# State-space layer: a Silu that waits for a tile's first sum only, some steps in another place, and the input products of two of sixteen states on GpSimd

**Profile.** One profiled execution on the slowest core, in us unless ns is written; L12 is line 12 of the kernel. 1 busy time (PEld: TensorE's weight loads), 2 busy tenths in 40 slices (PEclk: granted clock), 3 DMA queues, 4 the chain that ended last, 5 costly groups with the idle time before them and its releaser, 6 DMA issues.

```text
span 13713.1 us, 161052 instructions
## 1 busy us (share of the span) xinstructions
PE 12193.3 (89%) x34109; PEld 4484.8 (33%) x34285; DVE 10302.8 (75%) x13211; ACT 7816.4 (57%) x12823; POOL 7304.6 (53%) x5412
## 2 busy tenths in 40 slices
PE   4989999898999988888888888888888888888888
PEld 1333333333333333333333333333333333333333
DVE  6454545545454368988898898889888889889888
ACT  1333333333333357766677677777777777766776
POOL 6030311303030047777777777777777777777777
PEclk9989999898999989999999999999999999999999
DMA  2010010101000023333333333333333333333333
GB/s 54 2 26 9 20 27 2 26 2 26 9 20 2 2 104 138 138 138 138 138 138 138 138 138 138 138 138 138 139 137 140 142 139 137 140 141 138 138 138 138
DMA packets 372433, 1297.68 MB, mean 95 GB/s; under 512 B 177904, under 2 KB 177904, under 8 KB 231792
## 3 DMA queue, kind: packets, MB, share of 16 engines
q1 hardware_dynamic: 372336, 1296.81, 25.5%
HBM read 1246.07 MB, written 50.56 MB: 95 GB/s over the span
## 4 chain that ended last, share of the span: by engine, by line
DVE 17%; issue 16%; PE 16%; ACT 13%; DVEq 1%; ACTq 0%; POOL 0%; DMA 0%; POOLq 0%; SPq 0%
DVE bbank L905 9%; PE ybank L1140 6%; ACT da L1035 5%; DVE h L919 5%; PE bbank L1130 2%; PE pbank L1121 2%; PE ubank L1100 1%; PE vbank L1098 1%; ACT L976 1%; DVE yb L893 1%; PE ybank L1138 1%; DVE qn L897 1%; PE pbank L1116 1%; ACT so L1009 1%; ACT xc L968 1%
## 5 line engine op out<-in xcount | busy, mean ns | idle before, releaser
L838 POOL TENSOR_TENSOR pr<-h,cc 128x512 f32<-128x512 f32 x4110 | 5187.9, 1268 | 2088.0 <-DVE h L919 1912.6
L919 DVE TENSOR_TENSOR_SCAN h<-da,h,bbank 128x512 f32<-128x512 f32 x4110 | 5201.7, 1266 | 1.1 <-ACT da L1035 1.1
L1140 PE MATMUL ybank<-pr,m_small 128*128 128x512 f32 x8214 | 4415.9, 625 | 0.0
L905 DVE TENSOR_TENSOR bbank<-bbank,du 128x512 f32<-128x512 f32 x4111 | 2784.7, 677 | 899.1 <-PE bbank L1130 894.7
L1035 ACT ACTIVATE da<-dl,a 128x512 f32<-128x512 f32 x4114 | 2737.2, 713 | 18.5 <-DVE dl L886 2.4
L432 ACT ACTIVATE prob<-st 128x512 f32<-128x512 f32 x2048 | 1222.7, 597 | 2576.4 <-PE st L564 2576.4
L307 DVE TENSOR_REDUCE mpart<-s 128x1 f32<-128x512 f32 x2048 | 1322.5, 686 | 1091.1 <-PE s L530 1082.8
L564 PE MATMUL st<-qf,kf 65*128 (+1 forms) x4096 | 2122.6, 621 | 5.9 <-ACT qf L436 5.9
L1140 PEld LDWEIGHTS ybank<-pr,m_small 128*128 128x128 f32 x8214 | 1659.3, 204 | 969.4 <-issue 623.6
L1130 PE MATMUL bbank<-bcs,selb 96*128 96x512 bf16 x4113 | 1693.4, 412 | 230.8 <-DVE h L919 209.2
L240 POOL TENSOR_TENSOR rowsum<-xin 128x1024 f32<-128x1024 f32 x64 | 153.9, 2404 | 2997.0 <-PE vb L597 2907.9
(11 more groups left out here) (153 smaller groups left out, 11753.8 us busy)
## 6 DMA issues: line engine op xcount, KB each, us to landing
cc<-c_rows SPq DMA_DIRECT2D x1032, 1024.0 KB, 8.0
upw<-up SPq DMA_DIRECT2D x260, 256.0 KB, 9.4
xin<-x SPq DMA_DIRECT2D x128, 512.0 KB, 6.8
out<-ot SPq DMA_DIRECT2D x256, 128.0 KB, 2.3
zw<-zn_tokens SPq DMA_DIRECT2D x780, 32.0 KB, 9.7
c_rows<-crows SPq DMA_DIRECT2D x258, 32.0 KB, 1.7
zn_tokens<-znb SPq DMA_DIRECT2D x64, 128.0 KB, 2.0
a_small<-small SPq DMA_DIRECT2D x1, 1331.0 KB, 5.8
```

Of the source, the lines that this page charges most:

```text
L838: pool.tensor_tensor(pr[:, n % 8, :], h[:, n, :], cc[par][:, n, :], ALU.mult).then_inc(prod_done, 1)
L905: dve.tensor_tensor(bbank[n % 4][:, :], bbank[n % 4][:, :], du[par][:, :], ALU.mult)\
L919: dve.tensor_tensor_scan(h[:, n, :], da[:, n % 8, :], bbank[n % 4][:, :], h[:, n, TB - 1:TB], ALU.mult, ALU.add).then_inc(scan_done, 1)
L1140: pe.matmul(ybank[:, :], w("ident"), pr[:, n % 8, :], start=False, stop=(n == S - 1))\
```

**Old kernel.**

- median of three runs: 13710.69 us (13707.44 to 13711.41)
- the profiled execution: 13714.89 us, its span 13713.1 us
- TensorE matmuls busy: 12193.3 us, 89%
- VectorE busy: 10302.8 us, 75%
- ScalarE busy: 7816.4 us, 57%
- GpSimd busy: 7304.6 us, 53%
- granted TensorE clock, mean: 0.93 of 2.4 GHz

**Task.**

```python
xc = silu(causal_conv4(u @ in_w.T)[:, :128])           # z is the other half
dt, Bm, Cm = split(xc @ x_proj_w.T, (4, 16, 16))
delta = softplus(dt @ dt_proj_w.T + dt_proj_b)
A = -exp(A_log)
for t in tokens:                                        # 128 channels x 16 states
    h = h * exp(delta[t][:, None] * A) + (delta[t] * xc[t])[:, None] * Bm[t][None, :]
    ys[t] = h @ Cm[t]
y = (ys + xc * D) * silu(z)
out = silu(layernorm(y @ out_w.T @ proj_w.T + proj_b)) + u
```

**Patch.**

1. The Silu of xc waits for the first sum of the tile two before, not for all 16 of them.
2. B of states 10 and 15 goes another way. The projection yields their two rows once more beside the 16 rows of C; all 18 go through `c_rows`, and a fifth broadcast brings the two into `cc`. GpSimd multiplies them by du into `dbp` (SBUF), at its steps 2 and 10. TensorE's `spread_b` and VectorE's `inputs` leave these states out. Their decay is written into the free PSUM bank, at ScalarE's own step n instead of four states ahead, and the scan takes decay from PSUM and input from SBUF.
3. Steps move: the two small matmuls from TensorE's steps 5 and 7 to 6 and 9; the copies behind them from ScalarE's 6 and 8 to 7 and 10; square and logarithm from 6 and 9 to 8 and 11; cv, l2, du on GpSimd from 6, 7, 11 to 7, 8, 12; its residual sum from 6 to 4; dl on VectorE from 10 to 11.
4. To make room, ev, cv, lv and l2 overwrite av, ed, e1 and e1, with the waits that this needs; ed is made before lv. Only the constants that this layer uses are loaded, in two transfers.

```diff
+POOL_B = (10, 15)
+AT_STEP = {2: 0, 10: 1}
...
                     if not first:
-                        act.wait_ge(sum_mm, (tau - 1) * S)
+                        act.wait_ge(sum_mm, (tau - 2) * S + 1)
                         act.wait_ge(du_done, tau - 1)
                     act.activation(xc[par][:, :], vbank[:, :], ACT.Silu, bias=w("convb")).then_inc(xc_done, 1)
...
+            def inputs(k, g, par, count, first):
+                pool.wait_ge(b_in[par], count * 16)
+                if not first:
+                    pool.wait_ge(scan_done, (g - 1) * S + POOL_B[k] + 1)
+                pool.tensor_tensor(dbp[:, k, :], cc[par][:, S + k, :], du[par][:, :], ALU.mult).then_inc(dbp_done, 1)
...
+                if n in POOL_B:
+                    decay, inp = bbank[n % 4][:, :], dbp[:, POOL_B.index(n), :]
+                else:
+                    decay, inp = da[:, n % 8, :], bbank[n % 4][:, :]
-                dve.tensor_tensor_scan(h[:, n, :], da[:, n % 8, :], bbank[n % 4][:, :], h[:, n, TB - 1:TB],
+                dve.tensor_tensor_scan(h[:, n, :], decay, inp, h[:, n, TB - 1:TB],
```

More of the change, by code:

```diff
@@ L9 @@
+import math
 from contextlib import ExitStack
@@ L623 @@
 LAG = 3
+POOL_B = (10, 15)
+AT_STEP = {2: 0, 10: 1}
+NB = len(POOL_B)
+OWN = [n for n in range(S) if n not in POOL_B]
+TURN = [n if n in POOL_B else n - LEAD + 0.5 for n in range(S)]
+FIRST_AT = [sum(max(0, 1 + math.floor((TURN[n] - other) / S)) for other in TURN) for n in range(S)]
+DECAY_AT = [sum(1 + math.floor((TURN[n] - other) / S) for other in TURN) for n in range(S)]
 def mamba_phase(nc, zn, crow, small, sel, up, out):
@@ L682, in mamba_phase @@
         da = sb("da", [P, 8, TB])
-        cc = [sb(f"cc{i}", [P, S, TB]) for i in range(2)]
+        cc = [sb(f"cc{i}", [P, S + NB, TB]) for i in range(2)]
+        dbp = sb("dbp", [P, NB, TB])
         pr = sb("pr", [P, 8, TB])
@@ L729, in mamba_phase @@
         db_done = sem("db_done")
+        dbp_done = sem("dbp_done")
+        b_in = [sem(f"b_in{i}") for i in range(2)]
         da_done = sem("da_done")
@@ L748, in _ @@
         def _(sp):
-            sp.dma_start(wt[:, :], small).then_inc(small_in, 16)
+            sp.dma_start(wt[:, 0:P], small[:, 0:P]).then_inc(small_in, 16)
+            sp.dma_start(wt[:, P:], small[:, P + skip:NCOL]).then_inc(small_in, 16)
             sp.dma_start(selb[:, :, :].rearrange("p n m -> p (n m)"), sel).then_inc(small_in, 16)
@@ L829, in residual @@
                 pool.tensor_tensor(ot[par][:, :], so[:, :], ures[par][:, :], ALU.add).then_inc(add_done, 1)
+            def inputs(k, g, par, count, first):
+                pool.wait_ge(b_in[par], count * 16)
+                if not first:
+                    pool.wait_ge(scan_done, (g - 1) * S + POOL_B[k] + 1)
+                pool.tensor_tensor(dbp[:, k, :], cc[par][:, S + k, :], du[par][:, :], ALU.mult).then_inc(dbp_done, 1)
             def step(n, g, par, count, first):
                 c = g * S + n
+                if n in AT_STEP:
+                    inputs(AT_STEP[n], g, par, count, first)
                 if n % 4 == 0:
@@ L1032, in decay @@
                     act.wait_ge(dl_done, g + 1)
-                if not first or n >= 8:
-                    act.wait_ge(scan_done, c - 7)
-                act.activation(da[:, n % 8, :], dl[par][:, :], ACT.Exp, scale=a[:, n:n + 1]).then_inc(da_done, 1)
+                if n in POOL_B:
+                    if not first or n >= 4:
+                        act.wait_ge(scan_done, c - 3)
+                    to = bbank[n % 4][:, :]
+                else:
+                    if not first or n >= 8:
+                        act.wait_ge(scan_done, c - 7)
+                    to = da[:, n % 8, :]
+                act.activation(to, dl[par][:, :], ACT.Exp, scale=a[:, n:n + 1]).then_inc(da_done, 1)
             def step(n, g, par, first):
+                if n in POOL_B:
+                    decay(n, g, par, first)
                 if n + LEAD < S:
-                    decay(n + LEAD, g, par, first)
+                    if n + LEAD not in POOL_B:
+                        decay(n + LEAD, g, par, first)
                 else:
@@ L1124, in spread_b @@
             def spread_b(n, g, par, first):
+                if n in POOL_B:
+                    return
                 if n == 0:
@@ L1262 @@
         "inT": twice(l1("in_proj_w").T), "tapA": taps(3, 2), "tapB": taps(1, 0), "convb": col(l1("conv_b")),
-        "xpT": np.concatenate([xp[4:20].T, gap] * 3 + [xp[20:36].T, gap], 1), "xpdt": xp[0:4], "dtT": l1("dt_proj_w").T,
+        "xpT": np.concatenate([xp[4:20].T, gap] * 3 + [xp[20:36].T] + [xp[4 + n:5 + n].T for n in POOL_B] + [gap[:, 0:16 - NB]], 1), "xpdt": xp[0:4], "dtT": l1("dt_proj_w").T,
         "dtb": col(l1("dt_proj_b")), "Alog": l1("A_log"), "Dv": col(l1("D")), "outp": l1("out_proj_w"),
```

75 lines of the change are left out of this document (45 added, 30 removed).

**Outcome.** Run time went down by 8.2%.

The changed kernel takes **12588.35 us** (median of 4 runs, 12583.8 to 12591.87) against 13709.07 for the kernel before on the same chip: ratio 0.9183, 95% interval 0.9167 to 0.9198. The prediction was 12560.

The account below looks back on a forecast made before the run. VectorE was taken as the bound, plus 3.5 us a tile of waiting for late TensorE. Floor 29.0 + GpSimd 0.2 + clock 0.4 = 29.6 us a tile against 34.14, over 255 tiles: 12560 us, range 12430 to 12730.

Parts of the forecast that it names:

- it is wrong if VectorE waits for the decay of s10: Sign against the prediction: any wait of VectorE for s10's decay, which was forecast to come 0.8 us early.
- the idle time before the table load under 0.5 us: Sign for the prediction: ScalarE's idle time before the Silu's table load falls from 5.03 us to under 0.5.
- VectorE's floor of 29.0: VectorE's tile without waits, 30.1 us, less 1.2 for two multiplications fewer: 29.0 us a tile.
- the rival of 12400: Rival: no half clock and GpSimd in time, so VectorE's floor alone counts: 12400 us, chance 0.15.
- xc early, TensorE's pauses and the 3.5 us of waiting for B go: xc starts 4.6 us earlier, TensorE's two pauses vanish, and VectorE's 3.5 us a tile of waiting for B goes.
- 0.8 spare for the decay of s10: On ScalarE, s10's decay is ready at 18.7 us behind s15's scan; VectorE wants it at 19.5, so no cost.
- Clock 0.4: TensorE's pauses at s12 to s14 bring half clock in about one tile of three: 0.4 us a tile.
- GpSimd 0.2 late: GpSimd finishes du 13.8 us behind s7's scan, VectorE wants it at 13.6: 0.2 us a tile.
- New scan, PSUM, DMA at no cost: Scan at 1266 ns, exponential into PSUM at 0.72 us as into SBUF, added transfer of 1.4 us covered: no cost.
- TensorE still slow: Rival: the two pauses bring as much half clock as in today's longer tile: 32.1 us a tile, 13190 us, chance 0.12.
- GpSimd or the new scan: Rival: GpSimd's products late by a further us, or half the scan's upper bound: 30.8 us a tile, 12860 us, chance 0.13.
- The rival in which xc stays late, 13070: Rival: another wait holds the table load; only two products and the moved matmul count, 13070 us, or nothing; chance 0.03.

Follow-up runs that it names:

- combined kernel: Changed kernel plus table load behind the two decays, token matmuls behind s13, GpSimd's product for s15 at step 13: 12386.65 us, ratio 0.9035.
- The Silu's line alone: Kernel before with one line changed, the Silu of xc waiting for the first sum of the tile before it: 12701.44 us, ratio 0.9264.
- the early table load: Changed kernel with the Silu's table load issued by hand right behind the two decays, ahead of every wait: 12498.65 us, ratio 0.9114.
- the kernel with the tokens earlier: Changed kernel with the Silu's table load ahead of every wait, and token matmuls moved from behind s14 to behind s13: 12426.27 us, ratio 0.9064.
- a third state: Changed kernel with the Silu's table load ahead of every wait, and s2's product of B also on GpSimd: 12564.74 us, ratio 0.9168.

**Why the prediction was right, and where not.**

The mechanism was right in its main part, and one term of the sum was not. The prediction said that it is wrong if VectorE waits for the decay of s10, and VectorE does; it also wanted the idle time before the table load under 0.5 us, and in every second tile that is 1.54. That the time still lies 28 us from the forecast is in part luck: one cost was put at nothing and two others too high.

- *VectorE's floor of 29.0*: right. The combined kernel runs at 28.97 with hardly a wait; its 12387 us are the rival of 12400.
- *xc early, TensorE's pauses and the 3.5 us of waiting for B go*: right. The Silu's line alone shows it for xc and for B. The pause for the first copy of B goes only with the moved steps, and where it stays it costs nothing.
- *0.8 spare for the decay of s10*: **the step that failed.** Counted from the scan of s15 (at 9042.59) xc starts at 9047.26 or +4.67 in the second half of the pair, where 4.3 was forecast; the decay ends at 9061.87 or +19.28, and VectorE comes for it at 9062.06 or +19.47: 0.2 is spare, with the hand-over hardly 0.1. In the first half the table load stands behind the convolution, xc starts at +5.97 (9018.82 behind 9012.85), the decay ends at 9032.96 or +20.11, and VectorE waits. The length of ScalarE's row from xc to that decay was right: 14.14 us in the first half, where 14.2 was forecast, 14.61 in the second with a wait of 0.36 in it. What failed is the start of xc, and with it the statement that the moved decay costs nothing. It cost 100.1 / 255 = 0.39 us a tile; the early table load gave 90 us back, the decay one step earlier 142, less waiting for B included. The cause was visible in the order of the rows of the first half.
- *Clock 0.4*: the form was right, the size not. The two pauses are there (0.9 to 1.0 and 1.2 us, where 1.6 and 1.2 were forecast); 56 of 255 tiles lose about 1.0 us, where one in three was to lose 1.1: 58.3 / 255 = 0.23.
- *GpSimd 0.2 late*: 0.03 in the changed kernel, hidden in the wait for s10; 0.15 in the kernel with the tokens earlier (29.12 to 28.97 from it to the combined one).
- *New scan, PSUM, DMA at no cost*: right; 8 ns a scan, and one wait of 3.5 us for the new rows in the whole run.
- The sum: 28.97 + 0.39 + 0.23 = 29.59, where 29.75 was measured. The rows of waits count only idle time; from start to start the scan of s10 comes 0.45 late instead of 0.39. What makes up the other 0.1 is not shown. So 29.6 came near because 0.39 was missed while 0.17 for the clock and 0.17 for du were allowed in excess.
- *TensorE still slow, GpSimd or the new scan*: not so. The granted clock is 0.99 over the tiles, and waits for GpSimd's products with C appear only with a third state.
- *The rival in which xc stays late, 13070*: mis-sized by 500. It left out that the decay of s10 would then be late too (1.65 us a tile).
- *The moved steps* are what gave the decay of s10 its cover at all. The Silu's line and GpSimd's products together without them give 13596: they bring that decay forward past the last copy of B, ln and rs. No other gain of theirs shows, since with the decay at step 8 the old places give 12414.
- Slips without weight: new rows of B needed at 9039.8 have 9.3 us of cover behind a burst that ends at 9030.5, not 8; a spread that ends at 9041.40 leaves 0.45 up to yb at 9041.85, not 0.6; and a clock cost of nothing gives 12450, not 12430.

The Trainium skill (ScalarE: Activation LUTs, What ACT_TABLE_LOAD costs) gives 1283 ns for a table load and 2.66 us in all with its drain. The trace agrees with the former; a second part is not to be seen. Behind it, the load at 9017.53 takes 1.28, and xc starts at 9018.82; ahead of it, the two decays end at 9045.83, and the load starts at 9045.85.

**What to carry to other kernels.**

When a product moves to another engine, ask where the other operand of its consumer is made: here one exponential at the wrong place in ScalarE's row cost more than the product could bring, and its own place mattered more than all the moved steps. Read the order of both halves of an unrolled loop, for a load that a wait holds in one need not be held in the other. A small lateness pays in full only where no other wait of the bounding engine stands behind it: du's 0.15 us a tile gave 40 us in the kernel without other waits, its 0.03 gave nothing in front of the wait for s10.

**What was not expected of the hardware.**

A pause of VectorE comes back through TensorE's clock: with the steps back the wait for the decay rose from 0.39 to 2.95 us a tile, the granted clock fell from 0.99 to 0.92, and the tile grew by 4.0 us, not by 2.6; 1.0 of the rest is more waiting for B. Pauses of 0.8 to 1.1 and 1.2 us, one us of work between them, stand in the tiles of the kernel with the early table load, and 57 of 255 have a stretch at 1.2 GHz; with the second shortened to 0.15 none has. What picks the 57 no run shows, but with the first shortened to 0.37 in every second tile (the decay of s10 earlier) these tiles have none either. An exponential into PSUM took 0.68 us, into SBUF 0.71.
